# Layer 0 of a two-layer graph attention kernel turned over: weighted features stationary, mask halves moving 512 columns

### What does this kernel compute?

```python
def layer0_attention(x, in2, adj, W1, w2, b2, w3, b3):
    in_fts = in2 @ W1.T
    f1, f2 = in_fts @ w2 + b2, in_fts @ w3 + b3
    logits = adj * (f1[:, None] + f2[None, :])
    coefs = softmax(leaky_relu(logits, 0.01) - 1e9 * (1 - adj), axis=1)
    return coefs @ x
x = layernorm(x + layer0_attention(...))        # over the 128 features
x = layernorm(x + softmax(mask(beta * cosine(x, x), adj), axis=1) @ x)
```

### Which lines change?

The operands of layer 0's matmuls change places. The four weighted parts of a 128-row tile of x become the stationary operand (`xw`, 128 x 128 each), and U and L move past them, 512 columns at a time, so that the sums come out turned over: features on partitions, the block's 512 rows along the free axis. There are 128 columns and not 129: column 127 of x is subtracted from the others (the layer norm behind it takes out what a row's entries have in common) and its place taken by ones, for the denominator. `acc` has two sets, by the block's parity. After a block ScalarE copies the sums to SBUF, TensorE turns them back (eight transposes in fp32) between groups 1 and 2 of the next block, and ScalarE and DVE combine them. The tiny term against an empty sum is a bias of a copy and no matmul any more. Groups are four tiles (2048 wide) and not two; `upper` has four buffers and is made in place of the sign side, `lower` three; the finishing steps of DVE are put to other groups; the block loops are unrolled by two; preparation makes a shifted copy `xt` of x, ahead of the products.

```diff
+GJ0 = 4
+NG0 = JT // GJ0
+GW0 = GJ0 * BLK
+CG0 = CJ // GJ0
+UR = 4
+LR = 3
+SLOTS = (0, 1, 2, 0, 1, 2, 0, 1, 2, 0, 1, 2, 0, 1, 2, 1)
 MR = 4
...
             for k in range(STEPS):
-                pe.wait_ge(s_xin[k % RING], (k // RING + 1) * 16)
-                for w in range(2):
-                    pe.wait_ge(*product_sem(k, w))
+                pe.wait_ge(s_xt, k + 1)
                 for j in range(PC):
-                    mm = nc.tensor.matmul(ps_s[0:1, 0:XA], ones32[:, 0:1], x_ring[k % RING][:, j, :],
-                                          start=False, stop=False, skip_group_check=True)
+                    mm = nc.tensor.matmul(ps_s[:, 0:1], xt[:, k % 2, j, :], ones32[:, 0:1],
+                                          start=(k == 0 and j == 0), stop=(k == STEPS - 1 and j == PC - 1),
+                                          skip_group_check=True)
...
             def products(k):
                 dve.wait_ge(s_xin[k % RING], (k // RING + 1) * 16)
+                wait(dve, s_cs, k - 1)
                 wait(dve, s_lo, 2 * (k - 1))
+                raw = x_ring[k % RING]
+                nc.vector.tensor_tensor(xt[:, k % 2, :, 0:D - 1], raw[:, :, 0:D - 1],
+                                        raw[:, :, D - 1:D].to_broadcast([P, PC, D - 1]),
+                                        ALU.subtract).then_inc(s_xt, 1)
+                dve.wait_ge(s_xt, k + 1)
                 for w, factor in enumerate((b_col, d_col)):
                     if w == 1 and k in ACT_DX:
                         continue
                     nc.vector.tensor_tensor(
-                        wx[:, k % 2, w, :, :], x_ring[k % RING],
-                        factor[:, k * PC:(k + 1) * PC].unsqueeze(2).to_broadcast([P, PC, XA]), ALU.mult)\
+                        wx[:, k % 2, w, :, :], xt[:, k % 2, :, :],
+                        factor[:, k * PC:(k + 1) * PC].unsqueeze(2).to_broadcast([P, PC, D]), ALU.mult)\
                         .then_inc(product_sem(k, w)[0], 1)
...
     def invert():
         dve.wait_ge(s_open, (b + 2) * TB)
-        nc.vector.reciprocal(inv[:, :], sums[:, :, D]).then_inc(s_step, 1)
+        nc.vector.reciprocal(inv[:, :], sums[:, :, D - 1]).then_inc(s_step, 1)
     def residual():
         dve.wait_ge(s_step, base + 1)
         dve.wait_ge(s_x, (b + 1) * 16)
+        nc.vector.tensor_copy(y[:, :, D - 1:D], x_blk[:, :, D - 1:D])
         for i in range(TB):
             ins = nc.vector.scalar_tensor_tensor(
-                out=y[:, i, :], in0=sums[:, i, 0:D], scalar=inv[:, i:i + 1], in1=x_blk[:, i, :],
+                out=y[:, i, 0:D - 1], in0=sums[:, i, 0:D - 1], scalar=inv[:, i:i + 1], in1=x_blk[:, i, 0:D - 1],
                 op0=ALU.mult, op1=ALU.add)
         ins.then_inc(s_step, 1)
...
-        upper = sb("upper", [P, MR, GJ, BLK], BF16)
-        lower = sb("lower", [P, MR, GJ, BLK], BF16)
-        f1_next, s_f1row = t["f1_next"], t["s_f1row"]
-        f1_row = sb("f1_row", [P, BLK], F32)
-        part = sb("part0", [P, TB, XA], F32)
-        acc = ctx.enter_context(nc.psum_tensor("acc0", [P, TB, 512], F32))
+        upper = sb("upper", [P, UR, GW0], BF16)
+        lower = sb("lower", [P, LR, GW0], BF16)
+        turned = sb("turned", [P, 2, BLK], F32)
+        part = turned[:, 0, :].rearrange("p (i d) -> p i d", i=TB)
+        acc = ctx.enter_context(nc.psum_tensor("acc0", [P, 2, 2, BLK], F32))
+        back = ctx.enter_context(nc.psum_tensor("back0", [P, 2, TB, D], F32))
         mask16 = mask[:, :].bitcast(BF16)
-        s_f1use = sem("s_f1use")
         s_side = sem("s_side")
...
             def load_x(b):
                 wait(sp, s_step, (b - 1) * E0 + 2)
                 sp.dma_start(x_blk[:, :, :], x_rows[:, ds(b * TB, TB), :]).then_inc(s_x, 16)
+            def block_loads(b, par):
+                for c in range(OFF, OFF + NS):
+                    load_adj(nc, sp, t, adj_rows, b, c)
+                    if c == OFF + 4:
+                        load_f1(b + 1, 1 - par)
+                    if c == OFF + 10:
+                        load_x(b)
+                store_x1(nc, sp, f, xs_rows, b - 1)
+            sp.dma_start(f1_row[:, 1, :], f1_blocks[1:2, :].broadcast_to([P, BLK])).then_inc(s_f1row, 16)
             for c in range(OFF + 2, OFF + NS):
                 load_adj(nc, sp, t, adj_rows, 0, c)
-                if c == OFF + NS // 2:
-                    load_f1(1)
+                if c == OFF + 10:
                     load_x(0)
-            with sp.Fori(1, NB - 1) as b:
-                for c in range(OFF, OFF + NS):
-                    load_adj(nc, sp, t, adj_rows, b, c)
-                    if c == OFF + NS // 2:
-                        load_f1(b + 1)
-                        load_x(b)
-                store_x1(nc, sp, f, xs_rows, b - 1)
+            with sp.Fori(0, NB // 2 - 1) as n:
+                block_loads(2 * n + 1, 1)
+                block_loads(2 * n + 2, 0)
             for c in range(OFF, NS):
                 load_adj(nc, sp, t, adj_rows, NB - 1, c)
             load_x(NB - 1)
...
         @block.tensor
         def _(pe):
-            def block_sums(b, packs):
-                for g in range(NG):
-                    pe.wait_ge(s_lower, b * NG + g + 1)
+            def turn_back(b):
+                pe.wait_ge(s_out, b + 1)
+                pe.wait_ge(s_open, (b + 1) * TB)
+                for w in range(2):
                     for i in range(TB):
-                        if g == 0:
-                            pe.wait_ge(s_open, b * TB + i + 1)
-                            for n, row in enumerate((tiny_hi, tiny_lo)):
-                                nc.tensor.matmul(acc[:, i, 0:2 * XA], ones16[0:1, :], row[:, :],
-                                                 start=(n == 0), stop=False, skip_group_check=True)
-                        for j in range(GJ):
-                            for w, weights in enumerate((upper, lower)):
-                                for half in range(2):
-                                    at = (2 * w + half) * XA
-                                    mm = nc.tensor.matmul(
-                                        acc[:, i, w * XA:(w + 1) * XA],
-                                        weights[:, g % MR, j, i * P:(i + 1) * P],
-                                        mov[:, g * GJ + j, at:at + XA],
-                                        start=False, stop=False, skip_group_check=True)
-                        if g == NG - 1 and i < TB - 1:
-                            mm.then_inc(s_tile, 1)
+                        mm = nc.tensor.transpose(back[:, w, i, :], turned[:, w, i * P:(i + 1) * P], ident[:, :])
+                mm.then_inc(s_back, 1)
+            def block_sums(b, par, packs, finish):
+                for g in range(NG0):
+                    pe.wait_ge(s_lower, b * NG0 + g + 1)
+                    for j in range(GJ0):
+                        first = g == 0 and j == 0
+                        last = g == NG0 - 1 and j == GJ0 - 1
+                        for w, weights in enumerate((upper[:, g % UR, :], lower[:, SLOTS[g], :])):
+                            for half in range(2):
+                                mm = nc.tensor.matmul(
+                                    acc[:, par, w, :], xw[:, g * GJ0 + j, 2 * w + half, :],
+                                    weights[:, j * BLK:(j + 1) * BLK],
+                                    start=(first and half == 0), stop=(last and half == 1), skip_group_check=True)
                     mm.then_inc(s_used, 1)
-                    if g % 2 == 1 and g // 2 < packs:
-                        pack_load(nc, pe, t, b, OFF + g // 2)
-            with pe.Fori(0, NB - 1) as b:
-                block_sums(b, NS)
-            block_sums(NB - 1, NS - OFF)
+                    if finish and g == 1:
+                        turn_back(b - 1)
+                    if g < packs:
+                        pack_load(nc, pe, t, b, OFF + g)
+            block_sums(0, 0, NS, False)
+            with pe.Fori(0, NB // 2 - 1) as n:
+                block_sums(2 * n + 1, 1, NS, True)
+                block_sums(2 * n + 2, 0, NS, True)
+            block_sums(NB - 1, 1, NS - OFF, True)
+            turn_back(NB - 1)
         @block.scalar
         def _(act):
+            def take_sums(b, par):
+                act.wait_ge(s_used, (b + 1) * NG0)
+                act.wait_ge(s_open, (b + 1) * TB)
+                nc.scalar.activation(turned[:, 0, :], acc[:, par, 0, :], ACT.Copy)
+                nc.scalar.activation(turned[:, 1, :], acc[:, par, 1, :], ACT.Identity,
+                                     bias=tiny[:, 0:1]).then_inc(s_out, 1)
             def finish_part(b):
-                act.wait_ge(s_open, (b + 1) * TB)
+                act.wait_ge(s_back, b + 1)
                 for i in range(TB):
-                    if i < TB - 1:
-                        act.wait_ge(s_tile, b * (TB - 1) + i + 1)
-                    else:
-                        act.wait_ge(s_used, (b + 1) * NG)
```

(118 more changed lines are left out.)

60 lines of the change are left out of this document (29 added, 31 removed).

### What does the profiler show before the change?

How to read it: one execution, slowest core, us unless ns; L and a number is a source line. 1 busy time by engine, 2 the same in 40 slices (tenths; PEclk the granted TensorE clock), 3 DMA queues, 4 the chain that set the end, 5 groups by cost and what they waited for, 6 DMA issues and landing times.

```text
span 2757.7 us, 81257 instructions
## 1 busy us (share of the span) xinstructions
PE 2617.3 (95%) x32478; PEld 2119.2 (77%) x32478; DVE 2385.0 (86%) x4675; ACT 1439.1 (52%) x1937; POOL 134.7 (5%) x69
## 2 busy tenths in 40 slices
PE   6799999999999999999799999999999999999998
PEld 5688889988888889989566666666666666666666
DVE  7777778777777778778699999999999999999998
ACT  3665656555555656556344444444444444444444
POOL 1000000000000000000000000000000000000000
PEclk9899999999999999999999999999999999999999
DMA  7567777677767777675500000000000000000000
GB/s 262 190 222 235 234 250 257 222 235 239 227 226 232 235 248 258 221 239 178 146 1 8 8 4 8 4 8 8 4 6 5 8 4 8 4 8 8 4 8 8
DMA packets 192253, 322.43 MB, mean 117 GB/s; under 512 B 6374, under 2 KB 55846, under 8 KB 192038
## 3 DMA queue, kind: packets, MB, share of 16 engines
q1 hardware_dynamic: 188710, 306.44, 33.8%
q0 software_dynamic: 3328, 12.58, 1.3%
HBM read 302.19 MB, written 16.81 MB: 116 GB/s over the span
## 4 chain that ended last, share of the span: by engine, by line
issue 52%; POOL 0%; DVE 0%; ACT 0%; POOLq 0%; ACTq 0%
POOL rstd L1126 0%; ACT result L1104 0%; POOLq L1124 0%; DVE y L597 0%; POOL rstd L662 0%; DVE stats L562 0%; ACTq L894 0%; DVE mv L570 0%; DVE inv L591 0%; DVE ve L575 0%; DVE shift L1213 0%; POOL rnorm L664 0%
## 5 line engine op out<-in xcount | busy, mean ns | idle before, releaser
L759 PE MATMUL acc<-mov,lower 128*128 128x129 bf16 x8192 | 1018.1, 226 | 0.0
L759 PE MATMUL acc<-mov,upper 128*128 128x129 bf16 x8192 | 1017.3, 226 | 0.4 <-DVE lower L851 0.4
L1084 ACT ACTIVATE exps<-scores,beta_shift,beta_scale 128x1024 f32<-128x1024 f32 x512 | 615.2, 1204 | 707.2 <-PE scores L1021 629.7
L799 ACT ACTIVATE side<-f_row,f2big 128x512 bf16<-128x512 f32 x1024 | 662.0, 711 | 407.4 <-DVE upper L845 401.8
L1038 PE MATMUL acc<-mov,wts 128*128 128x257 f16 (+1 forms) x4096 | 749.7, 275 | 5.9 <-DVE low L1180 4.5
L1021 PE MATMUL scores<-xnt 128*128 (+1 forms) x3072 | 746.9, 380 | 0.0
L1040 PE MATMUL acc<-mov,low 128*128 128x129 f16 (+1 forms) x4096 | 719.6, 222 | 0.0
L759 PEld LDWEIGHTS acc<-mov,upper 128*128 128x128 bf16 x8192 | 648.2, 100 | 26.3 <-issue 25.7
L759 PEld LDWEIGHTS acc<-mov,lower 128*128 128x128 bf16 x8192 | 668.0, 101 | 0.0
L1172 DVE TENSOR_TENSOR wts<-exps,mask 128x1024 f32<-128x1024 f32 x512 | 619.4, 1220 | 41.5 <-ACT exps L1084 36.1
L1180 DVE TENSOR_TENSOR low<-wts 128x1024 bf16<-128x1024 f32 x512 | 618.8, 1219 | 0.0
(11 more groups left out here) (132 smaller groups left out, 745.7 us busy)
## 6 DMA issues: line engine op xcount, KB each, us to landing
stage<-in_adj SPq DMA_DIRECT2D x256, 1024.0 KB, 5.6
x_scratch<-x_flat SPq DMA_DIRECT2D x16, 768.0 KB, 8.2
space<-in_L_gnn_inlayer POOLq DMA_DIRECT2D x8, 1024.0 KB, 9.7
f_next<-f_scratch SPq DMA_DIRECT2D x16, 256.0 KB, 5.9
x_blk<-in_x SPq DMA_DIRECT2D x16, 256.0 KB, 5.6
wts<-x_scratch SPq DMA_DIRECT2D x8, 512.0 KB, 7.2
mov<-x_scratch SPq DMA_DIRECT2D x8, 512.0 KB, 7.3
x_blk<-x_scratch SPq DMA_DIRECT2D x16, 256.0 KB, 2.9
```

Source lines behind the costliest of these rows:

```text
L759: mm = nc.tensor.matmul(acc[:, i, w * XA:(w + 1) * XA], weights[:, g % MR, j, i * P:(i + 1) * P], mov[:, g * GJ + j, at:at + XA], start=Fa ...
L799: ins = nc.scalar.activation(side[:, g % 2, j * BLK:(j + 1) * BLK], f1_row[:, :], ACT.Relu, bias=f2big[:, jt:jt + 1], scale=BIG)
L1084: nc.scalar.activation(exps[:, g % 2, :], scores[:, g % 2, :, :].rearrange("p j i -> p (j i)"), ACT.Exp, bias=beta_shift[:, 0:1], scale=be ...
```

### What were the times without the change?

| what | before |
|---|---|
| span of the profiled execution, and the times of the three runs | 2757.7 us; 2764.57, 2754.89 and 2751.75 us |
| TensorE matmul busy | 2617.3 us (95%), 32478 instructions |
| TensorE weight load busy | 2119.2 us (77%) |
| DVE busy | 2385.0 us (86%), 4675 instructions |
| ScalarE busy | 1439.1 us (52%) |
| GpSimd busy | 134.7 us (5%) |
| U and L matmuls (L759), 128 x 129 | 2 x 8192, 1018.1 and 1017.3 us busy |
| DVE upper (L845) and lower (L851), 1024 wide | 512 each, 347.0 and 345.5 us busy |
| packs (L191) | 4096, 140.2 us busy |
| DMA | 322.43 MB, 117 GB/s over the span |

### What happened to the run time?

Faster: a run takes 5.7% less time than it did.

| | before | after |
|---|---|---|
| median | 2755.24 us (4 runs, 2751.75 to 2764.57) | 2598.86 us (4 runs, 2597.99 to 2599.82) |
| ratio | 1 | 0.9433 (95% interval 0.9419 to 0.9446) |
| TensorE's blocks in layer 0, first matmul to last | 97.9 to 1320 us | 108.5 to 1159.9 us |

The account below looks back on a forecast made before the run. TensorE was taken to bound layer 0 before and after, with DVE at nine tenths. 2755 - 1231 + 1048 (16 blocks of 65.5) + 11 = 2583, stated as 2590 us, 8 times in 10 between 2550 and 2660.

Parts of the forecast that it names:

- The rhythm of the matmuls: Layer 0, each block: 256 matmuls of 512 columns, 0.217 us each, take 55.5 us; 1024 of 129 took about 61.
- The start of a block: Layer 0, each block's start: a 4.8 us wait for DVE, itself waiting for the sums' read-out, counted as going.
- The second set of sums: Layer 0, between blocks: a second set of sums takes the read-out off the block's start; no separate size given.
- The tiny rows: Layer 0, opening of the sums: the tiny rows go; part of the other 9 us per block, no own size.
- The allowance of 1.7 us per block: Layer 0, each block: 1.7 us added to 63.8 for late lowers and late stage loads, giving 65.5.
- The turns: Layer 0, each block: eight fp32 turns, estimated at four times 59 ns each, 1.9 us.
- The stretch that the blocks' time was set against: Layer 0 before the change: 1231 us of the span, 76.9 us for each of 16 blocks, replaced by 1048.
- DVE and the transfers: Layer 0: DVE busy 57 to 58 us of 64 per block; adjacency arrives at 280 instead of 229 GB/s.
- Preparation and drain: Outside layer 0's blocks: preparation grows by some 8 us (eight subtractions ahead of the products), the drain by 3.
- The strongest way to the other side: Layer 0: stage-slot turns become round trips TensorE waits for; blocks stay 77 us, total 2766; called unlikely, slower given 0.03.

### Why the prediction of the total was right, and its account of the block's start wrong

The total: 2590 us was predicted (2550 to 2660), 2598.86 us measured, 156 us less than before. The main cause has two parts.

- At equal jumps of TensorE's loop, turning the layer over brought 94 us: with two blocks per turn of the loop on both sides, the old way (U and L stationary) has the ratio 0.9773 to the kernel before (2692.7 us), the new way 0.9433. The largest single gain in it is the rhythm of the matmuls, 84 us.
- The other 62 us came from a side effect that the prediction had no term for: the loop was written out by two for the two sets of sums, so it jumps back 6 times and not 14. The kernel before with only TensorE's loop written out by two took 2692.7 us, and the kernel before, measured beside it, 2756.81 us.

That the total came so near is in part luck. The prediction counted a wait at the start of each block as gone, for a reason that was not its cause; 8 of the 14 long waits did go, with the jumps, and smaller misses cancelled the rest.

The steps one by one:

- The rhythm of the matmuls, the main term: right. 256 matmuls of 512 columns were to take 55.5 us a block, and take 55.2 (0.2158 us each), against 60.5 for 1024 of 129 columns, 5.3 us less. 16 blocks of that are 84 us. The Trainium skill ("TensorE: Matmul & The Clock Gate", section "Wait — 56ns, not 53.3ns?") puts about 2.5 ns on top of each warm matmul's columns. For 512 columns the trace agrees, 215.8 ns. For the 129 columns it would make 56.3 ns, and the trace shows 59.1; the measurement decides.
- The start of a block: wrong. The prediction read "the wait of 4.8 us for DVE at the block's start (which itself waits for the sums to be read out)", and had the second set of sums take it away. The wait is TensorE's own: at the jump back it has to get the loop's body anew. In the kernel before, `lower` was ready at 632.84 us and the sums were read out at 634.51, and TensorE began at 638.71, behind a packet of the instruction queue. It stands 4.6 to 5.5 us at 13 of the 14 jumps (3.65 at the first) and then works for some 7.5 us at the lower clock. In the kernel after the wait is still there at every second block (4.65 to 5.94 us at six starts, and some 5 us at the lower clock). With the blocks written out, the old kernel has no wait of 0.4 us or more at any start, with its one set of sums. The whole cost of a jump is about 8 us in the kernel before (62 us for 8, 114 for 14) and about 6 in the kernel after (34 us by the medians, 38 by the spans, for 6).
- The second set of sums: right that it helps, wrong in why. With one set in the new kernel the time was 2635.23 us, 36 us more. The read-out of turned sums waits for ScalarE behind four sides (3.6 us instead of 0.97 at a start), and only at the starts without a jump; the second set made good a wait that the new order would have brought, not one that the kernel before had.
- The tiny rows: right that they go. Without them the old kernel with two blocks per turn took 27 us less.
- The allowance of 1.7 us per block "for late lowers and late stage loads": half of what stood there, and of another kind. The starts wait 0.97 us for `lower`, and the jumps cost 2.4 us per block on average (the 16 blocks take 1051 us with them and 1013 without), together 3.3. Stage loads held TensorE up by 0.5 us at most at a time in these blocks. The turns took 1.1 and not 1.9 us and the matmuls 0.3 us less than forecast, so that 65.5 us per block were forecast and 65.7 measured: the misses nearly cancel.
- The stretch that the blocks' time was set against: the prediction took 1231 us for the 16 blocks before the change, but from the first matmul to the last they take 1222. These 9 us, the 3 us more in the blocks and the 2.6 us more in preparation are nearly all of the 16 us between its sum of 2583 us and the measured time.
- DVE and the transfers: right. DVE is busy 56.5 us of 65.7 per block (57 to 58 forecast), the memory gives 265 GB/s where 280 were named, and 286 with the blocks written out, with hardly a wait for it.
- Preparation and drain: 8 and 3 us were forecast. The first matmul of layer 0 came 10.6 us later: DVE begins its products 2.7 us later (57.74 instead of 55.02 us; why is open), the shifted copy and the products take 6 us more, and the rest is the wider first group. The drain grew by 3.
- The strongest way to the other side, stage slots turning into waits, didn't happen: the stage loads land in 5.4 us, and a slot has two groups of 3.9 us for its turn.

Without any jump on either side (blocks written out, old way 2638.86 us, new way 2564.8 us, 75 us apart by the ratios) the account is this. In the two traces the 16 blocks take 1101 and 1013 us, 88 less: rhythm 84 and tiny rows 27 are gained, turns (15 times 1.1) and starts (15 times 0.97) cost 31, which explains 80 of the 88; 8 us stay unresolved. The blocks begin 13 us later and the drain is 3 us longer, and the rest of the span, layer 1, happens to be 6 us shorter in the second trace: 78 us between the two spans. The 19 us between these 75 and the 94 at equal jumps are the six jumps that both have there: they cost some 9 us each in the old kernel with two blocks per turn (2692.7 us with them, 2638.86 without) and about 6 in the new one.

That the length of the body decides, and not the jump, was shown by the new kernel with half of the packs' matmuls left out inside the loop: about 1625 instead of 2137 instructions, six jumps as before, no wait longer than 1.6 us, no packet of the instruction queue behind the loop's first turn, 2525.61 us. The Trainium skill ("Runtime: NRT & Kernel Launch", section "Instruction fetch mechanics") says that a taken branch whose target isn't in the current window of two pages forces a fetch of the target page by DMA before execution can go on, and gives a page as 256 instructions and TensorE's instruction memory as 2048. The traces agree with the fetch (one packet of 16 KB in the wait) and with 2048 (a body of 2137 stalls, 1625 does not, nor does layer 1's loop over its blocks with 1166). They don't agree with two pages for TensorE, by which 1625 and 1166 would stall as well; the measurement decides. No run tried a length between 1625 and 2137.

Left open: what the wait consists of besides its packet. Of the 4.80 us shown, 2.1 stand before the packet, 1.04 are the packet and 1.7 stand behind it. In the 14 waits of the kernel before it is the part before the packet that varies, from 0.85 us (in the wait of 3.65) to 2.8 us (in that of 5.5). The memory was busy with stage loads meanwhile (327 and 373 GB/s in the two waits shown), but no run took these away.

### What carries over to other kernels?

Before a wait at a block's start is given to another engine, look whether it stands at each turn of the engine's own loop: compare when the named releaser ended, look at the weight load or the row marked "issue" beside it, and look whether the instruction queue moves a packet inside the wait. The total of that queue's packets doesn't tell, as straight code is fetched too. A long body that jumps back costs twice, in the fetch and in the clock behind it; count its instructions, and write loops out, or shorten the body, on the engine that bounds. When a change alters a loop's turns on the way, measure that part alone on the old kernel: here it was 62 of 156 us, to be had by a few changed lines; with TensorE's blocks written out whole, the old kernel gained 114.

### What was not expected of the hardware?

- A jump back in TensorE's stream cost 4.5 to 6.1 us of standstill (3.65 at the first jump of the kernel before) with bodies of about 2137, 2621 and 5241 instructions, and nothing that can be seen with 1625 or, in layer 1, 1166. In the kernel before the wait ended 2.6 to 2.8 us after the start of its one instruction packet, at all 14 jumps.
- Straight code cost TensorE nothing: with all blocks of the new kernel written out (8192 matmuls with as many weight loads) the only waits over 0.3 us are those for `lower` and one of 0.36 us at a pack, and with those of the old kernel written out (20480 matmuls and as many weight loads) no start has a wait. The instruction queue moved 78 and 174 packets in these two.
- At the full clock a matmul of 129 columns came every 59.1 ns, and one of 512 every 215.8 ns, each with a fresh stationary operand: 5.3 and 2.5 ns above the columns at 2.4 GHz.
- Eight fp32 turns of 128 x 128 came in 1.09 us, where four bf16 passes each would take 1.9 us at 59 ns.
